# Four reorderings in a gated cross-attention and expert kernel: earlier roots, split scores, waits by tile, additions on GpSimd

**Profile.** One profiled execution on the slowest core, in us unless ns is written; L12 is line 12 of the kernel. 1 busy time (PEld: TensorE's weight loads), 2 busy tenths in 40 slices (PEclk: granted clock), 3 DMA queues, 4 the chain that ended last, 5 costly groups with the idle time before them and its releaser, 6 DMA issues.

```text
span 524.4 us, 7792 instructions
## 1 busy us (share of the span) xinstructions
PE 510.5 (97%) x2798; PEld 443.9 (85%) x2798; DVE 354.6 (68%) x765; ACT 276.4 (53%) x510; POOL 257.1 (49%) x209
## 2 busy tenths in 40 slices
PE   8999999999999999999999999999999999998995
PEld 7888888888888888878898899989999898987983
DVE  5887744477999478958739565754747656475287
ACT  6666666577555275355546646462554635444140
POOL 2223557084691000294735819659195692945500
PEclk9999999999999999999999999999999999999998
DMA  6889650114296977977795421904619064120103
GB/s 217 265 261 346 260 181 0 41 41 142 98 320 191 372 284 254 360 270 258 264 337 195 158 95 57 322 24 158 244 61 319 24 237 165 61 81 21 61 20 140
DMA packets 48565, 94.49 MB, mean 180 GB/s; under 512 B 2944, under 2 KB 21504, under 8 KB 48400
## 3 DMA queue, kind: packets, MB, share of 16 engines
q1 hardware_dynamic: 46800, 88.49, 48.6%
q10 hardware_dynamic: 1728, 5.52, 3.0%
HBM read 75.12 MB, written 18.87 MB: 179 GB/s over the span
## 4 chain that ended last, share of the span: by engine, by line
PE 76%; DVE 9%; DMA 6%; ACT 4%; issue 2%; POOL 1%; SPq 0%; DVEq 0%; ACTq 0%
PE ps L1541 19%; PE ps L1432 17%; PE ps L1464 14%; PE ps L1560 13%; PE ps L1502 5%; PE ps L1522 4%; PE ps L1531 3%; DMA art_raw<-in_a_t 2%; DMA g_scratch<-a 2%; DVE ring L963 2%; DMA xbuf<-in_x 1%; DVE xs L963 1%; PE ps L1549 1%; ACT ring L641 1%; DVE a L1121 1%
## 5 line engine op out<-in xcount | busy, mean ns | idle before, releaser
L1464 PE MATMUL ps<-ring,lhs 128*128 128x512 f32 x672 | 153.8, 390 | 0.0
L1464 PEld LDWEIGHTS ps<-ring,lhs 128*128 128x128 f32 x672 | 126.0, 188 | 26.6 <-issue 0.5
L1541 PE MATMUL ps<-art,xnt 128*128 128x288 f32 x768 | 109.8, 300 | 2.2 <-DVE xnt L963 2.1
L1541 PEld LDWEIGHTS ps<-art,xnt 128*128 128x128 f32 x768 | 104.8, 191 | 3.9 <-DVE xnt L963 2.6
L1432 PE MATMUL ps<-wq,wk 128*128 128x512 f32 x384 | 87.4, 389 | 0.4 <-ACT wq L671 0.4
L1432 PEld LDWEIGHTS ps<-wq,wk 128*128 128x128 f32 x384 | 71.9, 188 | 15.6 <-issue 0.5
L1560 PE MATMUL ps<-bt,zs 128*128 128x512 f32 x294 | 72.9, 395 | 0.0
L517 POOL TENSOR_TENSOR cn<-cn_raw,cn 128x512 fp32r<-128x512 f32 x32 | 41.3, 1313 | 52.4 <-ACT cn L641 52.4
L1560 PEld LDWEIGHTS ps<-bt,zs 128*128 128x128 f32 x294 | 53.8, 188 | 10.4
L517 POOL TENSOR_TENSOR lhs<-lraw,lhs 128x512 fp32r<-128x512 f32 x24 | 38.8, 1649 | 30.8 <-DVE lraw L963 16.9
L963 DVE TENSOR_TENSOR ring<-bq,ring 128x512 fp32r<-128x512 f32 x40 | 39.7, 1019 | 16.1 <-ACT ring L641 16.1
(11 more groups left out here) (154 smaller groups left out, 763.4 us busy)
## 6 DMA issues: line engine op xcount, KB each, us to landing
bq<-in_ctx_t SPq DMA_DIRECT2D x8, 1024.0 KB, 9.4
g_scratch<-a SPq DMA_DIRECT2D x8, 1024.0 KB, 7.6
xt<-in_x_t SPq DMA_DIRECT2D x8, 1024.0 KB, 7.5
gb<-g_scratch SPq DMA_DIRECT2D x8, 1024.0 KB, 9.7
xs<-in_x SPq DMA_DIRECT2D x16, 512.0 KB, 4.3
cn_raw<-in_ctx SPq DMA_DIRECT2D x16, 512.0 KB, 8.0
out_x<-xs SPq DMA_DIRECT2D x32, 256.0 KB, 2.1
xbuf<-in_x ACTq DMA_DIRECT2D x10, 512.0 KB, 4.1
```

The costliest lines, as they stand in the source:

```text
L1464: last = nc.tensor.matmul(ps[:, s % 2 * 4 + b, :], lhs[m][:, a, k, b * P:(b + 1) * P], ring[:, k, c, :], start=(k == 0 and q == 0), stop=( ...
L1541: last = nc.tensor.matmul(ps[:, 2 * i + h, 0:ZC], xnt[i][:, a, k, :], art[:, c, k, h, :], start=(n < 2), stop=(n >= 46))
```

**Timings so far.**

| what | value |
|---|---|
| time, median of 3 | 526.74 us |
| the profiled execution's own time | 526.23 us |
| its span | 524.4 us |
| TensorE matmul busy | 510.5 us (97%) |
| VectorE, ScalarE, GpSimd busy | 354.6, 276.4, 257.1 us |
| share of TensorE in the chain that ended last | 76%; VectorE 9%, DMA 6%, ScalarE 4% |
| granted TensorE clock, mean | 0.994 |
| DMA rate from 253 to 260 us, and from 264 to 282 us | mostly 300 to 418 GB/s; about 70 to 140 GB/s at 261 to 262 us |

**Computes.**

```python
def reference(x, ctx_4096, g_xattn, g_ffn, Wq, bq, Wk, bk, A_w, B_w, Wq_w, keys):
    # x, ctx: (16, 128, 1024); A_w: (512, 1024); B_w: (1024, 512); 64 experts of rank 8, top 16
    def attend(text, feat):
        Q = text @ Wq.T + bq
        K = feat @ Wk.T + bk
        return softmax(Q @ K.T / sqrt(1024)) @ feat
    def experts(x):
        scores = (x @ Wq_w.T) @ keys.T
        gate = top16_softmax(scores)
        z = (x @ A_w.T).reshape(..., 64, 8)
        return (z * gate[..., None]).reshape(..., 512) @ B_w.T * 2
    x = x + tanh(g_xattn[0]) * attend(layernorm(x), ctx)
    x = x + tanh(g_ffn[0]) * experts(layernorm(x))
    return x
```

**Modification.** Six edits are made. In slot 11, VectorE computes the reciprocal roots of the first norm (`rstd_of`) before two ring splits instead of after one of them, and ScalarE does two of the art copies after `take_cb` and two after `split_pt`. Two loads of B's parts (P5, P4) are issued in slot 13 instead of after slot 13, and ScalarE copies them before the first pair's `normalize` instead of in the second pair. The scores of the third pair are done in halves, before and after `transpose_xn(1, 0)`. The last round's first `experts_in` waits for its own tile only. In the last pair, GpSimd adds P1 to the x rows and to P7, and VectorE's split of the last z parts moves ahead of `add_p5`. The semaphores of context loads become five instead of one per tile.

```diff
@@ sync
                 if s == 13:
+                    sp.wait_ge(sl_done, Q4 * 13)
+                    load_bt(P5)
+                    load_bt(P4)
                     sp.wait_ge(c22_st, 32)
                     load_xs(1, 0)
                     load_xs(1, 1)
...
             sp.wait_ge(sl_done, Q4 * NS)
-            for m in (P5, P4, P3):
-                load_bt(m)
+            load_bt(P3)
@@ gpsimd, at the end
+            q = NPAIR - 1
+            pool.wait_ge(op1_set, q + 1)
+            tt(x_of(q, 0, 0), x_of(q, 0, 0), o_p1[:], ALU.add).then_inc(end_p1, 1)
+            tt(x_of(q, 0, 1), x_of(q, 0, 1), o_p1[:], ALU.add).then_inc(end_p1, 1)
+            pool.wait_ge(oe_set, q + 1)
+            tt(o_e[:], o_e[:], o_p1[:], ALU.add).then_inc(end_p7, 1)
@@ scalar
-                if s == 11:
-                    split_art(range(4, KD))
                 if s == 12:
                     split_cn(0, 0)
                 if s == 11:
                     take_cb(0)
+                    split_art(range(4, 6))
                     exp(0)
...
                 if s == 11:
                     split_pt(0)
+                    split_art(range(6, KD))
...
             square(0, 0)
             square(0, 1)
+            split_bt(P5)
+            split_bt(P4)
             normalize(0, 0)
...
-                if p == 0:
-                    split_bt(P5)
-                    split_bt(P4)
                 if p + 1 < NPAIR:
                     normalize(p + 1, 0)
@@ vector
                 if s + 1 < NS:
                     split_right(s + 1, 0)
+                if s == 11:
+                    dve.wait_ge(x_done, NT)
+                    dve.wait_ge(u2_set, Q4 * NPR)
+                    rstd_of(rs1[:], x1_var[:], 1.0 / D, ps[:, 2, 0:4 * NT], NT)
...
                 if s == 11:
-                    dve.wait_ge(x_done, NT)
-                    dve.wait_ge(u2_set, Q4 * NPR)
-                    rstd_of(rs1[:], x1_var[:], 1.0 / D, ps[:, 2, 0:4 * NT], NT)
                     softmax_head(0)
...
-            add_p5(q)
             dve.wait_ge(zc_hi, 4 * p + 4)
             tt(zs_end[:, ZS1:ZS4 + 1, 1]...
+            add_p5(q)
             add_p4(q)
             add_p3(q)
-            add_p1(p)
-            take_o11(p)
-            add_p7(p)
+            dve.wait_ge(o_done, o_count(p, P2))
+            dve.wait_ge(end_p1, 1)
+            tt(x_of(p, 0, 0), ps[:, o_banks(P2, p), :], x_of(p, 0, 0), ALU.add).then_inc(o11_set, 1)
+            dve.wait_ge(end_p7, 1)
+            row = x_of(p, 1).rearrange("p (h n) -> p h n", h=2)
+            tt(row, row, o_e[:].unsqueeze(1).to_broadcast([P, 2, H2]), ALU.add).then_inc(v21_set, 1)
+            dve.wait_ge(end_p1, 2)
             add_p6(p)
@@ tensor
                 if p == 0:
                     pe.wait_ge(pt_lo, 2)
-                    scores(2)
+                    scores(2, range(1))
...
                 transpose_xn(p + 1, 0)
+                if p == 0:
+                    scores(2, range(1, 2))
...
             p = NPAIR - 1
             q = p - 1
+            pe.wait_ge(xnt_lo, 4 * p + 2)
+            experts_in(p, 0)
             pe.wait_ge(xnt_lo, 4 * p + 4)
-            experts_in(p, 0)
             experts_in(p, 1)
```

More of the change, by code:

```diff
@@ L35, in gated_xattn_moe @@
     RD = keys_t.shape[0]
-    ZC = NB // 2 + NE // 2
     SCALE = float(D) ** -0.5
@@ L65, in at @@
             return nc.alloc_sbuf_tensor_at(name, shape, dt, offset=BASE + int(kb * 1024))
+        ZC = NB // 2 + NE // 2
         small_at = [204.0]
@@ L105, in c_rows, with c_turn @@
             return cfree[(t - 7) % 4] if 7 <= t < 15 else cbuf
+        def c_turn(t):
+            return (1 + (t - 7) % 4, (t - 7) // 4 + 1) if 7 <= t < 15 else (0, min(t, 7) + 1)
         XEARLY = 6
@@ L200, in gated_xattn_moe @@
         c11_st, c22_st, c21_st, c12_st = (sem(n) for n in ("c11_st", "c22_st", "c21_st", "c12_st"))
-        c_in, xe_in = sems("c_in", NT), sems("xe_in", XEARLY)
+        c_in, xe_in = sems("c_in", 5), sems("xe_in", XEARLY)
         x_in, c_done, x_done, x1s_sum, x1s_mean = (
@@ L222, in gated_xattn_moe @@
         o11_st, o22_st, o21_st, o12_st = (sem(n) for n in ("o11_st", "o22_st", "o21_st", "o12_st"))
-        dve_self, pool_self, act_self = sem("dve_self"), sem("pool_self"), sem("act_self")
+        end_p1, end_p7 = sem("end_p1"), sem("end_p7")
+        dve_self, pool_self = sem("dve_self"), sem("pool_self")
         block = ctx_mgr.enter_context(nc.Block())
@@ L351, in load_c @@
             def load_c(t):
-                sp.dma_start(c_rows(t)[:], ctx[t * P:(t + 1) * P, :]).then_inc(c_in[t], 16)
+                sp.dma_start(c_rows(t)[:], ctx[t * P:(t + 1) * P, :]).then_inc(c_in[c_turn(t)[0]], 16)
             def store_c(pr, q, src):
@@ L1130, in c_column @@
             def c_column(t):
-                dve.wait_ge(c_in[t], 16)
+                dve.wait_ge(c_in[c_turn(t)[0]], 16 * c_turn(t)[1])
                 nc.vector.scalar_tensor_tensor(c_rows(t)[:], c_rows(t)[:], 1.0, v_bc[:], ALU.mult, ALU.mult,
@@ L1319, in add_p6 @@
                 dve.wait_ge(o_done, o_count(q, P6))
-                dve.wait_ge(v11_set, q + 1)
+                if q < NPAIR - 1:
+                    dve.wait_ge(v11_set, q + 1)
                 dve.wait_ge(v21_set, q + 1)
@@ L1483, in biases, with scores @@
                 last.then_inc(uv_done, 1)
-            def scores(p):
+            def scores(p, part=range(2)):
                 b = score_bank(p)
@@ L1498, in scores @@
                 xt = xt0 if p == 0 else xt1
-                for i in range(2):
+                for i in part:
                     cols = slice(i * P, (i + 1) * P)
@@ L1503, in scores @@
                                          start=(k == 0), stop=(k == KD - 1))
+                if part[-1] == 0:
+                    return
                 for i in range(2):
```

**Outcome.** The kernel now needs 1.3% less time.

The kernel after takes 520.09 us (median of 4 runs, 519.82 to 520.31) where the kernel before takes 526.89 us (4 runs, 525.16 to 528.47). The ratio is 0.9871 with a 95% interval of 0.984 to 0.9903: 6.8 us faster, where 5.0 were forecast. The two profiled executions, 526.23 and 519.82 us, differ by 6.41 us, and so do their spans (524.4 and 518.0 us).

The account below looks back on a forecast made before the run. TensorE, busy 97% of the span, was taken to bound the kernel almost everywhere. The terms 1.3 + 1.9 + 2.1 + 1.1 - 1.4 sum to 5.0 us, from 526.74 to about 521.8 us, range 519.8 to 524.6.

Parts of the forecast that it names:

- Last round: Last round: the 2.11 us wait was for the second tile's low part, unneeded by the first tile's 48 matmuls; 2.1 us gained.
- Slot 11: Slot 11: earlier roots and later art copies remove the matmuls' 1.29 us wait for the first pair's probabilities; 1.3 us gained.
- The early loads of two parts of B: First pair: P5 and P4 loads delay the context tile 2.5 us, 1.45 us hides; 1.1 to 1.4 us becomes a stall.
- The feared slower outcome: First pair: queued loads hold ScalarE's in-order chain some 8 us instead of 1.4, ending near 528.5 us.
- Third pair: Third pair: half the scores cover the 1.86 us wait for the second normalized tile, gate no longer slowed; about 1.9 us gained.
- The end: Tail: VectorE loses 1.21 + 0.68 us of additions, but GpSimd needs three of about 1.3 us each; 1.1 us gained.

**Why the prediction was right, and where it was short.**

The kernel became 6.8 us faster (526.89 to 520.09 us, ratio 0.9871, 0.984 to 0.9903), within the forecast range of 519.8 to 524.6 us but near its lower end; 5.0 us were forecast, and of the chances the larger one (0.54) was on a change within 1%, where 1.3% came out. The main cause is the last round. There TensorE no longer waits for the second tile before it begins the first tile's matmuls, and that gained 3.9 of the 6.4 us by which the two profiled executions differ: 2.4 us of idle time, and 1.5 us because the 96 matmuls behind the wait no longer run partly at half clock (14.54 us before, 13.03 after).

- Last round, forecast 2.1 us, measured 3.9. This is the mis-sized step: the prediction priced the wait by its idle time and the product behind it as unchanged. In the kernel before, the granted clock behind that wait was 0.50 of 2.4 GHz for about 3 us. Two experiments show that the wait caused it. With the kernel before changed in this wait alone, the stretch from the z transposes to the end shrank by 3.87 us, the 96 matmuls took 13.02 us and the median was 523.52 us, 3.1 us lower. With the wait kept, but 15 matmuls whose results are thrown away in its place, the product began within 0.1 us of the same moment and took 13.06 us. That kernel's median was 525.46 us, 1.2 us lower although work was added, but the interval of its ratio is 0.9955 to 1.0, so the evidence is the product's length and not the median.
- The 1.5 us of lower clock are not paid in every execution. Of 26 runs of the kernel before on record beside the experiments, five show a mean granted clock of 0.997 and took 525.1 to 525.4 us; the other 21, at 0.987 to 0.995, took 526.0 to 532.0 us, and the traced one, at 0.994, is like these. With the wait filled by matmuls, nine of 12 runs show 0.996 or more, which makes chance an unlikely account of its one trace. Where the clock fell in the runs without a trace is not known.
- Slot 11, forecast 1.3 us, measured 1.4: the wait for the probabilities is gone. Which of the two moves there, the roots or the art copies, does it was not tried apart.
- The early loads of two parts of B, forecast as a loss of 1.4 us, measured 1.44. The size agrees partly by luck: the prediction's own working (2.5 us of delay less 1.45 us hidden) gives 1.05 us, its sum took 1.4, and the place was one step off. The prediction expected the stall at the second normalized tile, by a context tile that is pushed back in the queue. It came at the first, because ScalarE's in-order copies waited 2.05 and 1.11 us for the loads themselves (1.24 us of waiting on TensorE), a wait that the prediction did not price. With the copies moved away and the loads left early, the wait was 1.29 us and stood at the second tile, as forecast; with the loads put back too, there was neither, and the kernel took 518.73 us. So either mechanism is enough, they don't add, and together they take back all of slot 11's gain. The feared slower outcome, ScalarE held for some 8 us, did not come: the loads held it for 3.2 us.
- Third pair, forecast 1.9 us, measured 1.55; 0.39 us of waiting for the second tile's split is left. The prediction's condition, that the split scores help only because the P5 and P4 subtractions no longer fall on the gate, was tested: with these loads and copies put back, the split scores kept their place but TensorE waited 1.46 us for the gate, and the kernel took 520.16 us, as with the change. The wait had only moved from the first pair to the third. The reverse, an undisturbed gate with the scores unsplit, was not run.
- The end, forecast 1.1 us, measured 0.87. Of the 1.89 us of additions that VectorE lost, 0.75 came back as its wait for GpSimd's last addition, which leaves 1.14, as forecast. The rest is a wait of 0.24 us for ScalarE's copy ahead of the last z parts' split, which the edit moved forward and the prediction left out. This is read from the traces; no run undid it.

The medians differ by 0.4 us more than the two profiled executions. The four runs of the kernel before spread over 3.3 us; those of the kernel after, all at a mean granted clock of 0.997 to 0.999, spread over 0.5 us.

**What to carry to other kernels.**

Price a wait of the matmul engine by the granted clock behind it too: look at the stretch after each gap before you count the gap alone. When work is moved out of one engine's way, look for where an in-order engine must now wait for its data, and place such copies into a gap that the profile already shows (here 3.8 us on ScalarE). A split of work that fills a wait helps only if what stands behind it is ready earlier.

**What the runs showed of the hardware.**

- The clock fell after the matmuls had resumed, not in the gap: the first 1 us stretch behind the 2.11 us wait still had 0.94, the next three 0.50. Waits of 1.29 and 1.86 us in the same kernel left it at 1.00 behind them (below: the stretch in us, its length, TensorE's busy time and number of matmuls, the granted clock, the DMA share and GB/s). These are single places in one execution; what decides between them was not tried.

```profile
234.00:236.00 2.00, 2.00 (x10) 1.00 0.00 0
...
291.00:293.00 2.00, 2.00 (x19) 1.00 1.10 348
```

- With the two early loads and copies put back into their old places, GpSimd's subtractions (7.45 us for six, 1.24 us each) fell on the second pair's gate. Beside them VectorE's small gate operations took 1.21, 0.93 and 1.22 us instead of 0.22, 0.16 and 0.25, while the reciprocal (0.16 us) and the product that reads PSUM (0.69 us) kept their times. The Trainium skill, "SBUF — State Buffer" (Who interferes with whom), says that VectorE and GpSimd share one pair of ports which one instruction holds to its end, and that VectorE needs it with two inputs from SBUF or in the modes that read one tensor through two ports. The trace agrees with the first part: if the six subtractions take equal shares of the stretch from 278.75 us on (an estimate), three of them end at 281.23, 282.48 and 283.72 us, and the three slowed operations end just behind, at 281.36, 282.53 and 283.79 us. Which ports they used no trace shows.
